# Three TensorE transposes in the edge stages of a graph network written as matmuls with the identity

### What is the reference?

```python
# layer 0, for every edge
score = K[src] * Q[dst] / jnp.sqrt(jnp.float32(dh)) * Eh
score = jnp.exp(jnp.clip(score.sum(-1, keepdims=True), -5.0, 5.0))
wV = jax.ops.segment_sum(V[src] * score, dst, num_segments=N)
Z = jax.ops.segment_sum(score, dst, num_segments=N)
...
# layer 1, for every edge
e = jax.nn.leaky_relu(a_src[src] + a_dst[dst], NEG_SLOPE)
m = jax.ops.segment_max(e, dst, num_segments=N)
e = jnp.exp(e - m[dst])
denom = jax.ops.segment_sum(e, dst, num_segments=N)
alpha = e / (denom[dst] + SM_EPS)
out = jax.ops.segment_sum(alpha[:, None] * xl[src], dst, num_segments=N) + bias_gat
```

### What was edited?

Two transposes of the first edge stage and one of the second are issued as plain matmuls with the same operands: the data are the stationary operand and the identity the moving one. Places, order and semaphores stay. The transposes of the node stages stay as they are.

```diff
@@ first edge stage, turn_sums
                 alone(pe, m["passed"])
-                nc.tensor.transpose(ps_turn[:, b, 0:W], sums[:, b, 0:D], m["ident"][0:W, 0:W])
-                nc.tensor.transpose(ps_turn[0:H, b, W:2 * W], sums[:, b, D:D + H], m["ident"][0:W, 0:W]).then_inc(turned, 1)
+                nc.tensor.matmul(ps_turn[:, b, 0:W], sums[:, b, 0:D], m["ident"][0:W, 0:W], start=True, stop=True)
+                nc.tensor.matmul(ps_turn[0:H, b, W:2 * W], sums[:, b, D:D + H], m["ident"][0:W, 0:W],
+                                 start=True, stop=True).then_inc(turned, 1)
@@ second edge stage, turn_top
                 alone(pe, m["passed"])
-                nc.tensor.transpose(ps_top[0:W, u % 2, 0:P], top[:, u % 2], m["ident"][:]).then_inc(turned, 1)
+                nc.tensor.matmul(ps_top[0:W, u % 2, 0:P], top[:, u % 2], m["ident"][:], start=True, stop=True).then_inc(turned, 1)
```

### What does the profiler show before the change?

One profiled execution on the slowest core, in us unless ns is written; L12 is line 12 of the kernel. 1 busy time (PEld: TensorE's weight loads), 2 busy tenths in 40 slices (PEclk: granted clock), 3 DMA queues, 4 the chain that ended last, 5 costly groups with the idle time before them and its releaser, 6 DMA issues. The chain is left out here.

```text
span 4911.2 us, 75654 instructions
## 1 busy us (share of the span) xinstructions
PE 3425.7 (70%) x17379; PEld 2845.5 (58%) x17380; DVE 3231.0 (66%) x8776; ACT 1148.5 (23%) x4197; POOL 3368.8 (69%) x3413
## 2 busy tenths in 40 slices
PE   6878878787787777775185666666666666666662
PEld 5767767676676666664144555555555555555531
DVE  1977777777777777775665666666666666666665
ACT  3100000000000000000163333333333333333334
POOL 3677777777777777774417777777777777777702
PEclk9887787878878887886595555555555555555575
DMA  7666656666666666665422222222222222222213
GB/s 279 191 177 186 183 176 185 178 180 184 181 184 184 177 185 178 179 181 171 60 94 60 60 60 61 60 60 61 61 62 61 60 61 61 60 60 61 61 65 103
DMA packets 379108, 600.25 MB, mean 122 GB/s; under 512 B 151768, under 2 KB 204122, under 8 KB 377571
## 3 DMA queue, kind: packets, MB, share of 16 engines
q0 software_dynamic: 132880, 330.18, 25.5%
q1 hardware_dynamic: 244796, 259.34, 18.6%
q10 hardware_dynamic: 1392, 10.30, 0.9%
HBM read 558.13 MB, written 41.35 MB: 122 GB/s over the span
## 5 line engine op out<-in xcount | busy, mean ns | idle before, releaser
L384 POOL DMA_INDIRECT kv_g<-kv_table,idx x1661 | 1672.3, 1007 | 565.2 <-issue 493.5
L1078 POOL DMA_INDIRECT xg<-xl_table,idx x1661 | 1589.8, 957 | 526.0 <-issue 501.3
L442 PE MATMUL ps_sum<-kv_g,hot 128*64 128x136 f32 x3328 | 593.8, 334 | 437.5 <-issue 437.1
L1107 PE MATMUL ps_sum<-pw,xg 128*128 128x64 f32 x3328 | 819.0, 428 | 83.5 <-DVE pws L1217 78.3
L1107 PEld LDWEIGHTS ps_sum<-pw,xg 128*128 128x128 f32 x3328 | 740.8, 328 | 205.2 <-DVE pws L1217 205.2
L442 PEld LDWEIGHTS ps_sum<-kv_g,hot 128*64 128x64 f32 x3328 | 471.1, 164 | 504.3 <-issue 497.2
L1175 DVE SCALAR_TENSOR_TENSOR ps_lg<-raw 128x256 f32<-128x256 f32 x416 | 186.2, 448 | 716.6 <-ACT raw L1147 716.6
L429 PE MATMUL ps_pair<-w,eat 128*128 128x128 f32 x3328 | 599.5, 335 | 4.9 <-issue 4.9
L1096 PE MATMUL ps_tops<-ident,top 128*64 128x128 f32 x416 | 165.0, 397 | 623.9 <-DVE top L1189 618.5
L1147 ACT ACTIVATE raw<-adw,xg 128x64 f32<-128x64 f32 x1664 | 441.3, 336 | 618.2 <-DMA xg<-xl_table,idx 617.7
L429 PEld LDWEIGHTS ps_pair<-w,eat 128*128 128x128 f32 x3328 | 511.5, 235 | 107.5 <-issue 82.9
(11 more groups left out here) (142 smaller groups left out, 4463.0 us busy)
## 6 DMA issues: line engine op xcount, KB each, us to landing
eat<-in_edges SPq DMA_DIRECT2D x416, 256.0 KB
local<-local_table SPq DMA_DIRECT2D x416, 128.0 KB
kv_g<-kv_table,idx POOLq DMA_INDIRECT x1661
xg<-xl_table,idx POOLq DMA_INDIRECT x1661, 2.5
qw<-q_table SPq DMA_DIRECT2D x416, 32.0 KB
adw<-ad_row SPq DMA_DIRECT2D x416, 32.0 KB, 4.2
kv_table<-kv_out SPq DMA_DIRECT2D x25, 512.0 KB, 2.7
xl_table<-xl SPq DMA_DIRECT2D x25, 264.0 KB
```

Source lines behind the costliest of these rows:

```text
L384: nc.gpsimd.indirect_dma_start(out=kv[:, u, k, 0:2 * D], out_offset=None, in_=m["kv_table"], in_offset=bass.IndirectOffsetOnAxis(ap=idx[:, ...
L442: mm = nc.tensor.matmul(ps_sum[0:W, b, 0:D + H], hot[:, u % 4, k], kv[:, u, k, D:ROW0], start=(k == 0), stop=(k == K - 1))
L1078: nc.gpsimd.indirect_dma_start(out=xg[:, u, k], out_offset=None, in_=m["xl_table"], in_offset=bass.IndirectOffsetOnAxis(ap=idx[:, u // B, ...
L1107: nc.tensor.matmul(ps_sum[:, b, 0:W], xg[:, u, k, 0:D], pw[:, b, k], start=(k == 0), stop=(k == K - 1))
```

### How fast was the old version?

| | |
|---|---|
| time, median of 3 runs | 4920.21 us (4899.57 to 4921.85) |
| profiled execution, its own time | 4913.0 us |
| its span in the trace | 4911.2 us |
| PE (matmul) busy | 3425.7 us, 70% |
| PEld (weight load) busy | 2845.5 us, 58% |
| DVE busy | 3231.0 us, 66% |
| POOL busy | 3368.8 us, 69% |
| ACT busy | 1148.5 us, 23% |
| HBM traffic | 122 GB/s over the span |

### Did it help?

Run time stayed within half a per cent, up by 0.23%.

Over 32 runs of each, the kernel takes 4928.76 us (4916.75 to 4940.48) with the change and 4917.99 us (4899.57 to 4929.35) without: 10.8 us more by the medians, a ratio of 1.0023 with a 95% interval of 1.0016 to 1.003. That is within 0.5%, inside the forecast range, and yet a slowdown clear of noise where none was forecast.

A forecast was written before the change was run, and what follows sets the result against it. GpSimd's indirect gathers were taken to bound both edge stages, with TensorE's added passes absorbed in its idle time and 0 to 5 us of further waits on the path to the end: 4,918 us, between 4,898 and 4,936 us.

The forecast's parts named there:

- The limit: Both edge stages: GpSimd issuing four gathers per chunk, not TensorE, sets the time, 5.0 us a chunk, some 2,070 us a stage.
- 0 to 5 us of further waits: Path that sets the end: a few more waits for TensorE's sums add 0 to 5 us in all.
- The passes: Each replaced transpose becomes two passes with two weight loads: at most 0.46 us a chunk in first stage, 0.40 in second.
- the average over two clocks: First edge stage: TensorE busy 4.16 us a chunk, 4.62 us with second passes, still under GpSimd's 5.0 us.
- The prediction's way to a slower kernel: First stage, turn between two chunks' sums: 0.1 us passes to the gathers on each of 416 chunks, about 4,962 us.
- Absorbed by the eight chunks ahead: Edge stages: gathers run eight and sixteen chunks ahead, so turned sums or maxima some tenths of a microsecond later are absorbed.
- GpSimd's floor: First edge stage: gather of 946 ns (median) plus 0.30 us issue gives 1.25 us a gather, 5.0 us a chunk.
- The clock: Granted clock, 0.82 and 0.50 in the two edge stages, may rise with more matmul work, only lengthening TensorE's idle time.

### Why was the prediction nearly right, and where it was wrong?

**The limit was named rightly.** The prediction held that GpSimd's gathers, four for each of a stage's 416 chunks of edges, set both edge stages, that TensorE's added passes would go into its idle time, and that 0 to 5 us of further waits would be left on the path to the end. The two stages gained 257 us of TensorE time and the kernel lost 10.8 us (4917.99 to 4928.76 us, ratio 1.0023, 1.0016 to 1.003). In the second stage it held in full: with that stage alone changed the ratio was 1.0003 (0.9991 to 1.0015), and with three matmuls in place of one transpose, at 403 us more TensorE time in 1,950 us, it was 1.0005 (0.9995 to 1.0016).

**The passes were counted rightly.** Each one-record transpose became a two-record matmul: 416 to 832 for each of the three. The prediction allowed at most 0.46 us a chunk for them in the first stage and 0.40 us in the second; TensorE's busy time a chunk rose by 0.41 and 0.21 us. The Trainium skill, page "Perfetto Trace Analysis", section "Transposes", says to use a transpose and not a standard matmul for a logical transpose; the trace agrees, with 0.41 us more a chunk at half clock in the first stage.

**The step that failed was the average over two clocks.** The prediction set TensorE's mean of 4.16 us busy a chunk, 4.62 us with the added passes, against GpSimd's 5.0 us, saw room everywhere, and so put the whole cost at 0 to 5 us. It was 10.8 us (7.9 to 14.8 us by the interval of the ratio). The granted clock of 0.82 in that stage is a mixture of 2.4 and 1.2 GHz. In the stretches at 1.2 GHz TensorE is busy without a break and needs 6.23 us a chunk before and 6.64 us after, more than GpSimd in both. 51 chunks ran within 0.1 us of that pace before and 87 after. So in those stretches TensorE falls behind, and the added passes are no longer free: from a chunk's last gather to its sums the median went from 8.2 us to 9.3 us, and to 9.9 us with the first stage alone changed, while it stayed at 8.2 us in the two kernels with that stage left as it was.

**The main cause of the slowdown** is these added passes in the first edge stage. With the first stage alone changed the kernel took 4929.24 us against 4911.98 us (1.0034, 1.0018 to 1.0049), all of the cost and no less than the whole change. With the turn left as two matmuls and one of the four sum matmuls of a chunk taken out, so that a chunk at half clock is 6.19 us, it took 4898.21 us against 4915.22 us (0.9967, 0.9952 to 0.9981): the slowdown was gone. So the form of the turn alone does not cost; TensorE's work a chunk counts. A cost in proportion to that work is not shown: with each of the two matmuls issued twice the ratio was the same (1.0033, 1.0019 to 1.0048). The prediction's way to a slower kernel, 0.1 us passed on to the gathers at each chunk and 4,962 us in all, did not come about: gathers waited for sums 40 times before and 40 times after, 33.7 and 32.9 us in all.

**"Absorbed by the eight chunks ahead" was true of most waits, not of the rest.** The prediction held that sums which come later are absorbed, since the gathers run eight chunks ahead. The lag can reach the end of the stage in three ways. They were read from one profiled execution of each kernel; where a number lies no further out than in the two kernels whose first stage is the old one, it shows nothing of the change.

- The drain. The last sums start 10.2 us after the last gather before the change and 13.2 us after it with the change, 14.6 us with the first stage alone changed and 16.6 us with its matmuls issued twice. In the two kernels with the first stage left as it was it is 10.1 and 12.3 us.
- Waits at the start of the stage, where all eight slots are full. With the first stage alone changed, five further gathers waited 1.0 to 1.95 us each for sums, 8.8 us in sum, and with its matmuls issued twice four did, 10.2 us in sum. With the full change none did, as before: the clock rose there 3 us after the first sums, as it did before the change. In the two kernels with the first stage left as it was two and one did, for 1.5 us each, so part of this comes and goes with the clock.
- Longer gathers. A gather is lengthened by up to 0.86 us when VectorE's weighting of the values runs as it starts, or begins up to 0.30 us later: it then ends no sooner than 0.82 us after that instruction's end. The sum over 0.95 us a gather is 100.7 us before, 103.9 us after, 110.5 us with the first stage alone changed and 119.1 us with its matmuls issued twice; in the two kernels with the first stage left as it was it is 102.6 and 104.0 us. With the weighting cut to a 32nd it fell to 14.5 us and the kernel to 4822.78 us, 92 us less than the kernel before. The prediction took 946 ns as GpSimd's floor and did not ask what made the mean 1,007 ns.

So the three ways stand out where the first stage alone was changed. In the one traced execution of the full change, 7 us faster than the median of its runs, they hardly do.

The Trainium skill, page "SBUF — State Buffer", section "SBUF: two separate sides", describes a port pair that GpSimd shares with VectorE: of a VectorE operation with two SBUF inputs and a GpSimd operation that reads SBUF, the one that starts first gets the pair for its whole instruction and the other is blocked. The trace agrees as to who is held up (the weighting has two SBUF inputs, and 203 of the 205 long gathers had it running over them). It differs in that the gather is also held when it started first: at 2272.28 us it began 0.16 us ahead of the weighting and still took 1.67 us.

**The clock.** The prediction said that more matmul work might raise the granted clock, which would only lengthen TensorE's idle time. In the first stage it went from 0.82 to 0.80 with the change, and to 0.83 with the matmuls issued twice. Over the whole kernel it was 0.669 to 0.680 in 43 executions of the kernel before, 0.648 to 0.668 in 34 with the change, and 0.675 to 0.681 in seven with the matmuls issued twice. The lower clock alone is not the cost, for the kernel with one sum matmul fewer had it too (0.653 to 0.662) and was faster than before. With the matmuls issued twice only 68 chunks ran at the pace of half clock, at 7.28 us each. That is a likely reason why twice the passes cost no more (4933.34 us, 1.0033, 1.0019 to 1.0048); it was not tested apart.

**What stays open.** How the 10.8 us divide among the three ways is not settled. The kernel with fewer sum matmuls came out 17 us below the kernel before, though its pace at half clock is nearly the same (6.19 and 6.23 us) and more chunks ran at it (75 and 51). Its gathers were lengthened by only 85.9 us, 14.8 us less than before, which is most of the 16.3 us by which its first stage was shorter. Why fewer of its gathers met the weighting (159 over 1.0 us, 205 before) was not tried. The first stage alone (1.0034) came out above the full change (1.0023), but the intervals overlap.

### What carries over to other kernels?

Where the granted clock of a stage lies between its two levels, set an engine's time per step at 1.2 GHz, and not its mean, against the bottleneck: TensorE had room by the mean (4.16 of 5.26 us) and none at half clock (6.23 us). Work added off the critical path can then come back as a longer drain, as waits when the buffers are full, and as more collisions of the bottleneck's instructions with those of another engine. Before a difference of some microseconds between two traces is read as the change, compare it with a trace in which the stage was left as it was: here such stages differed by 7 us. If the bottleneck's instruction has a mean above its median, look up what ran over the long ones: here one VectorE instruction cost 92 us, many times what the change did.

### What did the runs show of the hardware?

- The clock stayed at 1.2 GHz (0.50) while TensorE was busy for 32.99 of 33 us, and for 1,950 us of the second stage at 67% busy, and at 88% with three matmuls for one transpose.
- More TensorE work a chunk lowered the granted clock of the first stage when it was added once (0.82 to 0.78 with the first stage alone changed), and not when it was added twice (0.83). Over the whole kernel it was 0.656 to 0.666 in eight executions and 0.675 to 0.681 in seven, against 0.669 to 0.676 before on that chip.
- A GpSimd indirect gather that starts while a VectorE instruction with two SBUF inputs runs, or up to 0.30 us ahead of it, ends no sooner than 0.82 us after the end of that instruction (305 gathers): 0.95 us became 1.47 and 1.67 us, and 1.80 us at most. One that started 0.38 to 0.75 us ahead of it was not lengthened (177 gathers, 0.94 to 0.96 us).
